# The fading of the running sums taken one chunk later in GpSimd's order, in the second edge stage of a graph network

## The edit

In POOL's list of the second edge stage the lag of `fade_acc` goes from 5 to 6. In step u POOL then fades for chunk u - 6, where it faded for chunk u - 5, and next issues the three gathers of chunk u. No other list, buffer or wait is touched.

```diff
-                run_chunks(pool, steps, ((5, fade_acc), (0, gather)), U1)
+                run_chunks(pool, steps, ((6, fade_acc), (0, gather)), U1)
```

## The program it belongs to

```python
k_rel = jnp.einsum('nhd,rhde->rnhe', k, rel_att)
key_e = k_rel[edge_type, edge_src]
val_e = v_rel[edge_type, edge_src]
att = (q[edge_dst] * key_e).sum(-1) * rel_pri[edge_type] / jnp.sqrt(jnp.float32(dk))
seg = edge_dst * r + edge_type
amax = jax.ops.segment_max(att, seg, num_segments=S)
ex = jnp.exp(att - amax[seg])
denom = jax.ops.segment_sum(ex, seg, num_segments=S)
w = ex / denom[seg]
hsum = jax.ops.segment_sum(w[:, :, None] * val_e, seg, num_segments=S)
```

## The kernel as it stood

| what | us |
|---|---|
| time, median of 3 runs (4482.0 to 4512.47) | 4506.19 |
| the profiled execution: its own time | 4511.14 |
| its span | 4509.4 |
| PE, DVE, ACT, POOL busy in the span | 3677.1, 3144.0, 2701.0, 2371.8 |
| PE busy in the 200 us from 3000 to 3200 us, in this stage | 183.48 |
| DVE, ACT, POOL busy in the same 200 us | 160.01, 157.48, 118.75 |

### One profiled run, no edit

The page is one execution under the profiler, slowest core; times in us unless marked ns, Lnnn a source line. Parts: engine busy times, 40 slices in busy tenths (PEclk is TensorE's granted clock), DMA queues, the critical chain, the costliest instruction groups (busy, mean ns, idle before and its releaser), DMA issues. The chain is left out here.

```text
span 4509.4 us, 107218 instructions
## 1 busy us (share of the span) xinstructions
PE 3677.1 (82%) x22829; PEld 2949.6 (65%) x22830; DVE 3144.0 (70%) x10199; ACT 2701.0 (60%) x8207; POOL 2371.8 (53%) x2549
## 2 busy tenths in 40 slices
PE   4956777777777777778869999999998998898897
PEld 3545555565555555556647777777777777777787
DVE  7755666666666666665547777778777887777675
ACT  3834545554554554544437777777777777777454
POOL 3645554444444444434435555556555555555576
PEclk8978888888888888889989989999999998899899
DMA  4976666666666666647667777777777777776664
GB/s 130 249 219 201 201 195 190 197 193 187 195 188 192 193 195 188 193 122 258 233 201 225 210 204 209 208 210 213 207 209 207 207 211 200 205 210 175 193 204 144
DMA packets 604965, 898.39 MB, mean 199 GB/s; under 512 B 208971, under 2 KB 418646, under 8 KB 604371
## 3 DMA queue, kind: packets, MB, share of 16 engines
q0 software_dynamic: 164240, 566.71, 41.8%
q1 hardware_dynamic: 440643, 330.78, 26.3%
HBM read 724.25 MB, written 175.28 MB: 199 GB/s over the span
## 5 line engine op out<-in xcount | busy, mean ns | idle before, releaser
L916 POOL DMA_INDIRECT kv<-kv_table,rec x832 | 827.9, 995 | 884.7 <-DVE msg L1053 584.4
L1598 POOL DMA_INDIRECT kv1c<-kv_table,rec x900 | 868.5, 965 | 305.5 <-issue 285.4
L954 ACT ACTIVATE gates<-gates_p 128x512 f32<-128x512 f32 x832 | 454.0, 595 | 718.7 <-remote 414.9
L1721 DVE CUSTOM_DVE_ANT_0 masked_scores<-score_p,far 126x384 f32<-126x384 f32 x1200 | 595.9, 552 | 65.5 <-DMA q_blk<-q_table 49.0
L1096 PE MATMUL qe_p<-q_blk,hotT 124*128 124x256 f32 x1664 | 301.9, 333 | 409.5 <-ACT hotT L937 171.8
L1643 ACT ACTIVATE wv<-kv1c,wv 128x64 f32<-128x64 f32 x2400 | 605.8, 335 | 17.7
L1096 PEld LDWEIGHTS qe_p<-q_blk,hotT 124*128 124x128 f32 x1664 | 255.4, 223 | 469.7 <-issue 261.7
L1823 PE MATMUL sum_p<-wv,hot 128*126 128x260 f32 x1800 | 547.1, 446 | 1.9 <-ACT acc L1667 1.3
L1779 PE MATMUL qe_p<-qrel,hotT 126*128 126x256 f32 x1800 | 484.7, 409 | 23.2 <-ACT hotT L1628 17.3
L1779 PEld LDWEIGHTS qe_p<-qrel,hotT 126*128 126x128 f32 x1800 | 379.9, 211 | 93.5 <-ACT hotT L1628 17.8
L1608 POOL TENSOR_TENSOR faded<-acc,fade 126x260 f32<-126x260 f32 x300 | 186.2, 621 | 484.2 <-ACT fade L1651 429.7
(11 more groups left out here) (291 smaller groups left out, 8068.6 us busy)
## 6 DMA issues: line engine op xcount, KB each, us to landing
key<-segment_keys SPq DMA_DIRECT2D x300, 192.0 KB
q_blk<-q_table SPq DMA_DIRECT2D x208, 256.5 KB
acc_table<-acc SPq DMA_DIRECT2D x300, 130.0 KB
qrel<-q_by_relation SPq DMA_DIRECT2D x300, 128.0 KB
feat<-in_edge_feat_t SPq DMA_DIRECT2D x208, 128.0 KB
agg_and_x_plus_h<-total SPq DMA_DIRECT2D x208, 128.0 KB
kv1c<-kv_table,rec POOLq DMA_INDIRECT x900
kv<-kv_table,rec POOLq DMA_INDIRECT x832
```

The lines of the kernel that those rows point to most:

```text
L916: pool.indirect_dma_start(kv[it.slot(AHEAD)][:, t, :], None, c["kv0_d"], bass.IndirectOffsetOnAxis(ap=rec[k][:, t, 0:1].bitcast(I32), axis ...
L954: act.activation(gates[k][:, t, :], gates_p[t][:], ACT.Silu).then_inc(gates_ready, 1)
L1598: pool.indirect_dma_start(kv[k][:, t, :], None, c["kv1_d"], bass.IndirectOffsetOnAxis(ap=rec[k][:, t, 0:1].bitcast(I32), axis=0)).then_inc ...
L1721: dve.tensor_tensor_reduce(junk[k][:, h], score_p[:, :, h, :], far[it.slot(U1)][:], 1.0, -BIG, ALU.subtract, ALU.max, top[s][:, h:h + 1]). ...
```

## Forecast, written ahead of the run

PE was taken to set the pace of the stage; with work unchanged and only DVE's 4.8 us wait for gathered rows to gain, the sum was 0 to -5 us, giving 4503 us, range 4476 to 4530 us.

## Measured

The kernel now needs 0.52% more time.

The change made the kernel slightly slower. The median of 33 runs is 4530.05 us (4481.38 to 4546.04) against 4506.19 us (4474.8 to 4528.51) of the kernel before, also over 33 runs: a ratio of 1.0052, with a 95% interval of 1.0036 to 1.0068, or 24 us. It is within 1%, but clear of the noise.

What follows compares the result with a forecast made beforehand.

Steps and rivals of the forecast that it cites:

- the most likely class: Whole kernel: time within 1% of before, given a chance of 0.90.
- PE sets the pace of the stage: Second edge stage: PE busy 183.48 of 200 us, its value sums waiting only 0.7 us in 1700 us.
- POOL has time to spare: Second edge stage: POOL busy 118.75 of 200 us, idle 383.6 us over 282 chunks waiting for ACT's fade.
- the carried sum keeps its times: ACT's fade, POOL's product, PE's addition: each fading still starts when ACT's fade is there; slack before PE adds, 1.2 us.
- the gather can go one chunk earlier: POOL's gather, about 6 us ahead of need: 114 record loads issued before the 113th gather, and its buffer free.
- a stall at the moved loop branch: POOL's loop boundary: about 2 us stall, PE waiting about 1 us in 50 rounds, 4556 us; slower by over 1%, 0.05.
- the sum: Whole kernel: no work added or removed, only DVE's 4.8 us wait for gathered rows to gain, so 0 to -5 us.

## Review

### Why the prediction was wrong, though close

The prediction was 4503 us, no change, with 4476 to 4530 us as its range. The kernel took 4530.05 us against 4506.19 us, a ratio of 1.0052 (1.0036 to 1.0068): within 1%, as the most likely class said, but just past the end of the range, and slower beyond the uncertainty of the measurement, where 0 to 5 us of gain had been worked out.

- **That PE sets the pace of the stage and POOL has time to spare** held as far as it matters here. POOL's gathers started late by 54 us in sum in the changed kernel. A kernel in the old order whose gathers also wait for the next chunk's loads leaves POOL idle as long (327.9 us ahead of the gathers between 2400 and 4100 us, 323.9 us in the changed kernel) and took 1.0002 of the time before.
- **That the carried sum keeps its times** held in the trace: POOL's product starts a median 0.28 us after ACT's fade in both kernels. Between 2400 and 4100 us it is later than that by more than 0.15 us in 7 of some 280 chunks, 4.1 us in sum (before in 2, 0.6 us).
- **That the gather can go one chunk earlier because its loads and its buffer are there** was right of the buffer and wrong of the loads. The values in the buffer had been read at least 3.48 us before each gather started. The loads were judged from one moment, in which 114 had been issued when the 113th gather was due. Issued isn't landed: when loads held a gather back, it started about 5 us after the last of them had been issued, and between 2400 and 4100 us the gathers of the changed kernel stood idle for 40.0 us named after the loads and for 21.9 us named after the values' weighing, which by these times were late loads as well. The trace of the kernel before has 1.4 and 5.0 us of this, but a kernel in the old order, with only the branch moved, has 27.6 and 21.6 us, so it isn't the change's own. And this error cost nothing: with both waits put into the old order, in every step, the kernel took 1.0009 of the time before.
- **That a stall at the moved loop branch would be the way to slower** (about 1 us in each of 50 rounds) was wrong. No row gave the 2 us of stall that it supposed, and with both lags raised by one, so that only the branch moves, the kernel took 1.0006.
- **The step that failed is the sum: that fetching a chunk earlier only takes waits away.** It was sized at 0 to -5 us and measured +24 us. The changed order itself costs that: it measured 1.0052, again 1.0083 (1.0057 to 1.0108), and 1.0049 (1.0025 to 1.0074) with the code moved, against 0.9993 to 1.0009 for four kernels in the old order that have its other new properties in turn: the branch, the wait for loads, the wait for values, both waits. That the forecast still came within 1% is luck as far as this cost goes, since nothing in its sum bounded it.

The main cause, then, is the earlier fetching itself, that gather(c+6) instead of gather(c+5) stands behind fade(c). It is shown by exclusion, by 1.0083 beside 1.0009 on the same chip for two kernels with the same waits, which differ besides only in the place of POOL's branch, in how the waits are written, and in a set of loads at the end.

What in it costs is open. The one thing that it is known to loosen, DVE's wait for the gather in flight, was 4.8 us of idle time in the kernel before. With this wait put back, the changed kernel took 1.0066; but the three instructions that this needs cost 1.0030 in the kernel before, and what is left (1.0036) is too near to both answers. That three instructions which wait for nothing can cost 1.0030 is also a warning: a shift of some hundredths of a microsecond in each chunk of DVE's work is enough for a good part of 24 us, and no run separates such a shift from the fetching.

The traces don't settle it either. All four profiled executions in the new order (the changed kernel twice, the one with the code moved, the one with DVE's wait put back) took 4497 to 4504 us, 13 to 29 us less than the medians of their kernels; the six in the old order took 4501 to 4514 us, from 2 us below their medians to 19 us above. So the profile has the order of the two reversed in the total. Taken apart, the second edge stage itself, from its first gather to its last fading, was longer in the new order (1849 to 1869 us, mean 1857 us, against 1830 to 1854 us, mean 1844 us), and the work ahead of it, which the change doesn't touch, was shorter (the first gather started at 2294.7 to 2309.1 us, against 2308.5 to 2339.3 us). That points to the stage, but the ranges overlap, only one or two executions of each kernel were traced, and the steady part of the stage hardly differs: from the 13th to the 289th chunk 1681 to 1688 us in the new order (1700 us with DVE's wait put back) and 1668 to 1687 us in the old. No row of these traces can be named as the place of the loss.

### What to carry to other kernels

A count of transfers issued ahead isn't a count of transfers landed: take the distance from the last issue to the first use over many chunks, its low end above all, before a load is called ready. A wait that is named after an engine is checked against the end of that engine's work: here the values had been read over 3 us before, and it was the loads. And where several engines are each busy 79 to 92% of a stage, a change that is meant only to give slack can come out half a per cent slower; that size is measured with many runs, and two single traces can't explain it, since two executions of kernels with equal times differed here by 24 us in that stage (1830.3 and 1854.3 us), and since the traced executions of one order were all shorter than usual. Before a cause is read from the difference of two traces, look for it in a third kernel that is known to take the same time.

### What the runs showed of the hardware that had not been expected

- A second product of 0.62 us behind POOL's first one, in 96 places and with nobody waiting for it, cost 453 us, 4.7 us each. DVE stood still ahead of its masked maxima for 5.3 us at a time (377.5 us in 71 times between 2400 and 4100 us; 38.4 us in 26 times in the kernel before, and 82 to 87 us in four others that take the same time), in the stop that was looked at with its inputs ready and while POOL worked with pauses of at most 0.31 us. The mean granted clock of PE fell with it: 0.81 of full speed from 2700 to 3100 us, where it was 0.94, so more of the stretch was spent at the lower of its two levels (1.2 and 2.4 GHz); ahead of such a stretch PE had sat idle for up to 6 us, waiting for DVE. The mechanism wasn't isolated.
- DVE's small `capped` product (two inputs in SBUF, 0.16 us as a rule) took over 0.25 us, mostly 0.4 to 0.6 us, in 19 chunks of the kernel before and in 48 of the changed one. In all of these it overlapped POOL's fading of the sums and ended 0.02 to 0.04 us after it, and in all but one of them the fading had started first. The Trainium skill, "SBUF — State Buffer", section "Who interferes with whom", says that a DVE instruction with two SBUF inputs contends with a GpSimd instruction that reads SBUF, and that the one that was issued first keeps the other out until it ends; the traces agree but for that one, in which the product had started 0.21 us ahead of the fading. It isn't the cause of the result: the kernel with only the branch moved has 40 such products and took 1.0006, and all 300 products together took 67.4 us in the changed kernel and 54.1 us before. By the same section an instruction with at most one SBUF input doesn't contend outside the modes that use both ports, and the masked maxima have one of their inputs in PSUM, so that rule doesn't account for their stops.
- Three instructions of synchronisation per chunk on DVE, with nothing to wait for, put into the kernel before, cost 0.3% (1.0030, interval 1.0010 to 1.0050): 14 us for 300 chunks, 0.05 us each, though DVE is busy only 80% of the stage.
